# Mixture-of-experts loop: gathered rows cast on ScalarE and VectorE and transposed by DMA three tiles ahead, with the last experts' weights staged in another order

**Profiler page.** How to read it: one execution, slowest core, us unless ns; L and a number is a source line. 1 busy time by engine, 2 the same in 40 slices (tenths; PEclk the granted TensorE clock), 3 DMA queues, 4 the chain that set the end, 5 groups by cost and what they waited for, 6 DMA issues and landing times.

```text
span 500.6 us, 7944 instructions
## 1 busy us (share of the span) xinstructions
PE 384.5 (77%) x2353; PEld 266.9 (53%) x2362; DVE 253.3 (51%) x471; ACT 227.2 (45%) x378; POOL 214.7 (43%) x212
## 2 busy tenths in 40 slices
PE   0545677857776852614799999999999999999981
PEld 0543554744674631612465566666666666666650
DVE  4695995697577376386856622222222222222220
ACT  1392596367487864161285333333333333333320
POOL 2347737536664125003053645444444444444321
PEclk9977678779969865555999999999999999999996
DMA  6873167614601742914667454444444444444333
GB/s 253 333 280 145 52 251 278 238 43 155 224 17 42 257 178 84 363 79 126 224 182 235 71 98 87 85 84 84 84 84 84 84 84 84 84 83 84 63 43 42
DMA packets 19461, 68.20 MB, mean 136 GB/s; under 512 B 2480, under 2 KB 2480, under 8 KB 15472
## 3 DMA queue, kind: packets, MB, share of 16 engines
q0 software_dynamic: 8736, 20.45, 22.8%
q1 hardware_dynamic: 7008, 40.13, 21.6%
q10 hardware_dynamic: 3696, 7.34, 3.8%
HBM read 49.04 MB, written 18.87 MB: 136 GB/s over the span
## 4 chain that ended last, share of the span: by engine, by line
PE 50%; DVE 21%; POOL 10%; DMA 7%; ACT 6%; issue 4%; POOLq 0%; SPq 0%; DVEq 0%; ACTq 0%
PE pH L1332 25%; PE pY L1349 13%; POOL xn L374 6%; DVE w_lo L489 5%; PE pA L1316 3%; DMA x_in<-x_t 3%; DMA w_stage<-wexp 2%; PE pB L1340 2%; DVE r_st L665 1%; POOL w_hi L411 1%; ACT xn L885 1%; DVE y_tmp L657 1%; PE pY L1256 1%; POOL r_rstd L418 1%; DVE x_st L498 1%
## 5 line engine op out<-in xcount | busy, mean ns | idle before, releaser
L1332 PE MATMUL pH<-w_hi,first_space 128*128 x624 | 147.4, 315 | 4.0 <-DVE first_space L814 4.0
L1332 PE MATMUL pH<-w_lo,first_space 128*128 x312 | 98.2, 315 | 0.0
L1332 PEld LDWEIGHTS pH<-w_hi,first_space 128*128 128x128 f16 x624 | 61.4, 98 | 36.6 <-issue 5.9
L1349 PE MATMUL pY<-w_hi,first_space 128*128 x234 | 76.0, 379 | 1.5 <-DVE first_space L825 1.5
L820 DVE SCALAR_TENSOR_TENSOR csc_bc<-pH,first_space 128x352 f32<-128x352 f32 x39 | 20.4, 524 | 93.9 <-ACT first_space L1071 93.9
L1071 ACT ACTIVATE first_space<-pH 128x352 f32<-128x352 f32 x39 | 18.1, 464 | 105.5 <-PE pH L1332 101.1
L448 POOL DMA_INDIRECT rows<-x_in,turn_ix x33 | 56.7, 1717 | 16.8 <-issue 16.8
L825 DVE TENSOR_TENSOR first_space<-pB,first_space 128x384 f16<-128x384 f32 x39 | 21.7, 558 | 64.2 <-ACT first_space L1075 64.2
L1081 ACT ACTIVATE x_in<-pY,y_tmp 128x512 f32<-128x512 f32 x39 | 26.8, 687 | 56.2 <-PE pY L1349 54.9
L452 POOL COPY turn_ix<-y_tmp 128x2 uint32 (+1 forms) x34 | 7.4, 217 | 91.9 <-ACT x_in L1081 49.1
L1349 PE MATMUL pY<-w_lo,first_space 128*128 x117 | 44.3, 379 | 0.0
(11 more groups left out here) (202 smaller groups left out, 698.1 us busy)
## 6 DMA issues: line engine op xcount, KB each, us to landing
w_stage<-wexp SPq DMA_DIRECT2D x12, 1088.0 KB, 5.5
w_hi<-w_turned SPq DMA_DIRECT2D x4, 1024.0 KB, 6.0
w_hi<-w_t SPq DMA_DIRECT2D x4, 1024.0 KB, 7.0
w_hi<-x_t SPq DMA_DIRECT2D x4, 1024.0 KB, 5.8
rows<-w_hi ACTq DMA_DIRECT2D x4, 1024.0 KB, 4.8
x_in<-x_t SPq DMA_DIRECT2D x3, 1024.0 KB, 6.9
xn_rows<-w_lo ACTq DMA_DIRECT2D x3, 1024.0 KB, 8.0
w_hi<-wexp SPq DMA_DIRECT2D x2, 1088.0 KB
```

Source lines behind the costliest of these rows:

```text
L1332: last = pe.matmul(pH[part][:, 0:H], xs[:, k, :], weights(ws, e, lo, lo + H), start=(k == 0 and m == 0), stop=(k == KD - 1 and m == 2))
L1349: last = pe.matmul(pY[0][:, :], hs[:, k, :], weights(ws, e, lo, lo + D), start=(k == 0 and m == 0), stop=(k == KH - 1 and m == 2))
```

**Timings so far.**

| | before |
|---|---|
| median of 3 runs | 498.56 us (496.22 to 502.35) |
| the profiled execution's own time | 502.35 us |
| its span in the profile | 500.6 us |
| PE busy | 384.5 us (77%) |
| DVE busy | 253.3 us (51%) |
| ACT busy | 227.2 us (45%) |
| POOL busy | 214.7 us (43%) |
| four identity products for the rows, all tiles (L1316) | x156, 23.9 us |
| accumulating DMAs in the loop (L448) | x33, 1717 ns each on GpSimd |
| gathers in the loop (L444) | x33, 1026 ns each on GpSimd |

**Reference program.**

```python
x = x + jnp.tanh(g_xattn[0]) * _L0_xattn_ref(_layernorm(x), fside_BxS2xS2_0, ctx_1024)
x = x + jnp.tanh(g_ffn[0]) * _L0_ffn_ref(_layernorm(x), Wg, W1, W2, W3)

def _L0_ffn_ref(x, Wg, W1, W2, W3):
    scores = jnp.einsum('btd,ed->bte', x, Wg)
    topk_s, topk_i = jax.lax.top_k(scores, 2)
    probs = jax.nn.softmax(topk_s, axis=-1)
    w = jnp.einsum('btk,btke->bte', probs, onehot(topk_i))
    for e in range(8):
        h = silu(x @ W1[e].T) * (x @ W2[e].T)
        y = y + w[..., e:e + 1] * (h @ W3[e].T)
    return y
```

**Modification.** The four identity products per tile are gone. ScalarE casts the gathered rows from SBUF to a float16 half, VectorE makes the other half, both untransposed, side by side in one of three buffers of 128 x 1024 float16. SyncE then issues one transposing DMA per tile, SBUF to SBUF (256 KB), into one of three buffers that TensorE reads as the left operand of `up`. Casting runs three tiles ahead of `up` (`XG` = 3), gathering six tiles ahead (`AHEAD` = 6, before 5). The weights of experts 3, 4 and 7 get staging places of their own; 3 is loaded and split earlier, 7 and 6 are loaded from ScalarE's queue, and the splits of 5, 7 and 6 are done a half at a time after the tiles 0 to 5, with 7 before 6. The accumulating DMAs, their order and their waits on each other stay as they are.

```diff
--- before.py
+++ after.py
...
-HIGH_BEFORE = {2: 5, 3: 6, 5: 7}
-LOW_BEFORE = {1: 4, 3: 5, 4: 6, 6: 7}
+SPLITS = (0, 1, 2, 3, 4, 5, 7, 6)
+HIGH_AFTER = {1: (7, 0), 2: (7, 1), 3: (6, 0), 4: (6, 1)}
+LOW_AFTER = {0: (5, 0), 1: (5, 1), 2: (7, 0), 3: (7, 1), 4: (6, 0), 5: (6, 1)}
...
+        XG = 3
+        AHEAD = 2 * XG
+        id_pitch = NT + 2
         gather_id = y_tmp[:, 0, NT:2 * NT].bitcast(U32)
-        add_id = y_tmp[:, 0, 2 * NT:3 * NT].bitcast(U32)
+        add_id = y_tmp[:, 0, NT + AHEAD + id_pitch:2 * NT + AHEAD + id_pitch].bitcast(U32)
...
-        x_hi = inv_bc[:, :].bitcast(F16)[:, 0:D].rearrange("p (k m) -> p k m", k=KD)
-        x_lo = inv_bc[:, :].bitcast(F16)[:, D:2 * D].rearrange("p (k m) -> p k m", k=KD)
+        x_parts = [xqT[:, 0:2, :].rearrange("p k m -> p (k m)").bitcast(F16),
+                   xqT[:, 2:4, :].rearrange("p k m -> p (k m)").bitcast(F16), inv_bc[:, :].bitcast(F16)]
+        turned = [a_flat[:, 0:D].bitcast(F16), a_flat[:, D:2 * D].bitcast(F16), xn[:, XG, :].bitcast(F16)]
+        xT = [m.rearrange("p (k m) -> p k m", m=P) for m in turned]
...
-        late_stage = [w_hi[:, E - 1, :].bitcast(F32), w_lo[:, E - 1, :].bitcast(F32)]
-        OTHER_STAGE = (READY + 1, READY + 3)
+        own_stage = {3: [w_lo[:, 4, :].bitcast(F32), w_hi[:, 5, :].bitcast(F32)],
+                     4: [w_hi[:, 7, :].bitcast(F32), w_lo[:, 7, :].bitcast(F32)],
+                     7: [w_hi[:, 6, :].bitcast(F32), w_lo[:, 6, :].bitcast(F32)]}
+        SHARED = [e for e in SPLITS if e not in own_stage]
 
         def stage_of(e):
 
-            return late_stage if e in OTHER_STAGE else [w_stage[0][:, :], w_stage[1][:, :]]
+            return own_stage[e] if e in own_stage else [w_stage[0][:, :], w_stage[1][:, :]]
...
+        STAGED_THERE = {4: 3, 5: 3, 7: 4, 6: 7}
+
+        def split_no(e, n):
+
+            return 2 * SPLITS.index(e) + n + 1
+
+        def load_w(eng, e):
+            if e == 3:
+                eng.wait_ge(s["a_s"], T * B)
+            elif e == 4:
+                eng.wait_ge(s["x_out_s"], 16 * B)
+                eng.wait_ge(s["router"], B)
+            elif e == 7:
+                eng.wait_ge(s["xn2_out_s"], 16 * B)
+            for n, (lo, hi) in enumerate(PIECES):
+                if e in SHARED[1:]:
+                    eng.wait_ge(s["wlo_s"], split_no(SHARED[SHARED.index(e) - 1], n))
+                eng.dma_start(stage_of(e)[n], wexp[e, :, lo:hi]).then_inc((wl_own[e] if e in wl_own else wl)[n], 16)
...
-            load_w(2)
+            load_w(sp, 3)
+            load_w(sp, 2)
 
             wait(sp, "xn2_s", T * B)
             sp.dma_start(xn2_rows[(B - 1) * S:B * S, :].rearrange("(t p) d -> p t d", p=P), xn2).then_inc(s["xn2_out_s"], 16)
-            for e in range(READY, E):
-                load_w(e)
+            load_w(sp, 5)
+            load_w(sp, 4)
+
+
+            for t in range(NT):
+                sp.wait_ge(s["x_lo_s"], t + 1)
+                if t >= XG:
+                    sp.wait_ge(s["up"], t - XG + 1)
+                sp.dma_start_transpose(xT[t % XG], x_parts[t % XG]).then_inc(xT_s[t % XG], 16)
...
             for t in range(AHEAD):
                 if t >= XG:
-                    g.wait_ge(s["pXt"], t - XG + 1)
+                    g.wait_ge(s["x_lo_s"], t - XG + 1)
...
-                    g.wait_ge(gathered[j], (i + 2) * 16)
+                    g.wait_ge(s["x_lo_s"], t + AHEAD - XG + 1)
...
-            def low_x(t):
+            def low_x(t, j):
                 v.wait_ge(s["x_hi_s"], t + 1)
-                v.tensor_tensor(x_lo[:, :, :].rearrange("p k m -> p (k m)"), pA[0][:, :],
-                                x_hi[:, :, :].rearrange("p k m -> p (k m)"), ALU.subtract).then_inc(s["x_lo_s"], 1)
-
-            def tile(t, more=True):
+                v.tensor_tensor(x_parts[j][:, D:2 * D], xg[:, j, :], x_parts[j][:, 0:D], ALU.subtract
+                                ).then_inc(s["x_lo_s"], 1)
+
+            def tile(t, j, more=True):
                 v.wait_ge(s["gate_s_s"], t + 1)
                 wait(v, "pTt", t)
                 v.scalar_tensor_tensor(out=h[:, 0:H], in0=pH[1][:, 0:H], scalar=1.0 / WSCALE, in1=gate_s[:, :],
                                        op0=ALU.mult, op1=ALU.mult).then_inc(s["h_ready"], 1)
                 if more:
-                    low_x(t + 1)
+                    low_x(t + XG, j)
                 v.wait_ge(s["h_hi_s"], t + 1)
                 v.tensor_tensor(h_lo[:, :, :].rearrange("p k m -> p (k m)"), pB[0][:, 0:HP],
                                 h_hi[:, :, :].rearrange("p k m -> p (k m)"), ALU.subtract).then_inc(s["h_lo_s"], 1)
-
-            low_x(0)
-            split_low(READY)
+                if isinstance(t, int) and t in LOW_AFTER:
+                    split_low_piece(*LOW_AFTER[t])
+
+            split_low(3)
+            for t in range(XG):
+                low_x(t, t)
             for n_v, src in enumerate((p_hi[:, :, :], prob_lo)):
                 prob_b = src.rearrange("p k i -> p (k i)").rearrange("p (j a) -> p j a", a=1).to_broadcast([P, J, NT])
                 last = v.tensor_tensor(prob_entry[:, :, n_v, :], in_tile, prob_b, ALU.mult)
             last.then_inc(s["table_free"], 1)
-            tile(0)
+            split_low(4)
+            tile(0, 0)
             v.wait_ge(s["table"], 2)
             step(v.tensor_copy(tab[:, 1:3, :], pY[1][:, 0:2 * NT].rearrange("p (v t) -> p v t", v=2)))
 
             step(v.tensor_tensor(slot_w, tab[:, 1, :], tab[:, 2, :], ALU.add))
             v.wait_ge(s["gate_t_s"], 1)
             v.tensor_scalar(slot_w, slot_w, gates_t[:, 1:2], 1.0 / WSCALE, ALU.mult, ALU.mult).then_inc(s["idx_s"], 1)
-            for t in range(1, E - 1):
-                if t in LOW_BEFORE:
-                    split_low(LOW_BEFORE[t])
-                tile(t)
-            with v.Fori(E - 1, NT - 1) as t:
-                tile(t)
-            tile(NT - 1, more=False)
+            for t in range(1, PEELED * XG):
+                tile(t, t % XG)
+            turns = (NT - XG) // XG
+            with v.Fori(PEELED, turns) as i:
+                for j in range(XG):
+                    tile(i * XG + j, j)
+            for t in range(turns * XG, NT):
...
+            split_high(3)
             act.wait_ge(s["used_s"], 1)
             act.wait_ge(s["rt"], GAP_STEP)
             act.activation(ex, gap, ACT.Exp).then_inc(s["exp_s"], 1)
-            split_high(READY)
-            split_high(READY + 1)
-
-            def high_x(t):
-                act.wait_ge(s["pXt"], t + 1)
-                act.activation(x_hi[:, :, :].rearrange("p k m -> p (k m)"), pA[0][:, :], ACT.Copy).then_inc(s["x_hi_s"], 1)
+            load_w(act, 7)
+            split_high(4)
+
+            def high_x(t, j, turn):
+                act.wait_ge(gathered[j], (turn + 1) * 16)
+                wait(act, xT_s[j], turn * 16)
+                act.activation(x_parts[j][:, 0:D], xg[:, j, :], ACT.Copy).then_inc(s["x_hi_s"], 1)
...
-            high_x(0)
+            for t in range(XG):
+                high_x(t, t, 0)
+            split_high(5)
             gate(0)
-            high_x(1)
+            high_x(XG, 0, 1)
             high_h(0)
             act.wait_ge(s["idx_s"], 3)
-            turns = NT // XG - 1
-            for i in range(PEELED):
-                for j in range(1, XG + 1):
-                    t = i * XG + j
-                    if t in HIGH_BEFORE:
-                        split_high(HIGH_BEFORE[t])
-                    gate(t)
-                    high_x(t + 1)
-                    weigh(t - 1, j - 1, i * 16 if i else None)
-                    high_h(t)
-            with act.Fori(PEELED, turns) as i:
+
+            def turn(i):
                 for j in range(1, XG + 1):
                     t = i * XG + j
                     gate(t)
-                    high_x(t + 1)
-                    weigh(t - 1, j - 1, i * 16)
+                    if not isinstance(t, int) or t + XG < NT:
+                        high_x(t + XG, j % XG, i + j // XG + 1)
+                    weigh(t - 1, j - 1, i * 16 if not isinstance(i, int) or i else None)
                     high_h(t)
+                    if isinstance(t, int) and t in HIGH_AFTER:
+                        split_high_piece(*HIGH_AFTER[t])
+                    if isinstance(t, int) and t == 2:
+                        load_w(act, 6)
...
-            def turn_x(t, j, count):
-                pe.wait_ge(gathered[j], count)
-                wait(pe, "x_lo_s", t)
-                for k in range(KD):
-                    last = pe.transpose(pA[0][:, k * P:(k + 1) * P], xg[:, j, k * P:(k + 1) * P], ident[:, :])
-                last.then_inc(s["pXt"], 1)
-
             def weights(half, e, lo, hi):
                 return half[:, bass.ds(e, 1), lo:hi].rearrange("p a n -> p (a n)")
 
-            def up(t, e):
-                pe.wait_ge(s["x_lo_s"], t + 1)
+            def up(t, e, j, turn):
+                pe.wait_ge(xT_s[j], (turn + 1) * 16)
```

(94 more changed lines are left out.)

**Forecast.** TensorE bounds the loop before; after, the chain of accumulating DMAs at 6.10 us a tile. Gains of 6 and 4 us, start even, make 10, less 7 for new traffic: 495 us, between 481 and 514.

**Outcome.** The kernel now needs 3.1% more time.

| | before | after |
|---|---|---|
| median of 12 runs each | 499.27 us (494.82 to 503.8) | 513.72 us (509.26 to 521.72) |
| ratio after / before | | 1.0308, 95% interval 1.0261 to 1.0355 |
| the profiled execution's own time, its span | 502.35 us, 500.6 us | 517.04 us, 515.3 us |
| PE busy | 384.5 us | 369.1 us |
| packets under 512 B on the DMA queues | 2480 | 43664 |

The medians are over all runs; single runs of every kernel came out over 1.5% above its fastest, and the ratios with their intervals leave those out.

What follows compares the result with a forecast made beforehand.

Steps and rivals of the forecast that it cites:

- adds landing 0.6 us later: Tile loop, strongest opposite case: slow or queue-holding transposing DMAs delay each add, 6.7 us a tile, kernel about 512 us.
- the start of the loop as even: Loop start: two casts and a DMA replace TensorE for first rows, against earlier, halved splits; no net change.
- the 10 us that the prediction expected of the loop: Tile loop: 6 us from 33 tiles and 4 us from the last six, before the cost of new traffic.
- the splits being done in halves: Loop start: splits coming in halves were set against the longer way of the first rows; no separate size.
- it is split sooner: Loop start: expert 3's earlier split was set against the longer way of the first rows; no separate size.
- need 6.10 us a tile: Tile loop: successive accumulating DMAs, 5.39 us to the waiting copy, next at 412.69, set this pace whatever TensorE does.
- The four identity products were priced rightly: Tile loop, TensorE: they hold 0.44 us of 6.28 us a tile; removal leaves 5.84, worth 17 us over 39 tiles.
- 0.18 us a tile: Tile loop: gain kept for each of 33 tiles once the chain of adds binds, 6 us.
- a faster tail: Last six tiles: row numbers read without the copy, about 5.4 us each, 4 us more gained.
- adds that land 0.2 us later: Tile loop: a 256 KB transpose per tile beside add and gather delays adds, costing 8 us over 39 tiles.

**Why the prediction was wrong.**

It said 495 us, a little under the time before, and the kernel took 513.7 us, 1.031 (1.026 to 1.036) times the time before. The time lies just inside the range of 481 to 514 us and close to the 512 us that the prediction named for adds landing 0.6 us later; that is luck, as the adds of the steady loop landed no later and the time was lost elsewhere.

**The main cause, the load of one expert's weights beside transposing DMAs.** The step that failed was the sentence that took the start of the loop as even: it set a longer way of the first rows against earlier splits, and put at nothing the weights that are still being loaded when the transposing DMAs begin. The changed kernel loads the 2.2 MB of weights of expert 6, which is split last, from ScalarE's queue at 255.8 us, when SyncE's queue moves transposing DMAs. The pieces took 29.5 us to land (5.5 in the kernel before), and the gather issued beside them was waited for until 27.7 us after its issue. ScalarE, VectorE and TensorE stood for 23.3, 23.4 and 20.3 us, and the three tiles around it took 46.3 us against 20.7 before. This was shown in three ways. Without that load, whose expert then computes with wrong weights, the three tiles took 26.8 us and the kernel 491.1 to 499.3 us in four runs; with plain copies of the same bytes in place of the transposing DMAs, so that the rows stay unturned, 28.4 and 498.3 us; with all work kept and only the load put in line with the transposing DMAs on SyncE's queue, which also issued it 5 us sooner, 27.7 and 498.4 us, 0.998 (0.993 to 1.002) times the kernel before. So the load and the transposing DMAs in flight together are worth 18 to 20 us of the three tiles, more than the whole loss of 14.5 us.

With the load in line the kernel is still not faster by the 10 us that the prediction expected of the loop. In the profiles, the way from ScalarE's table load to the last tile is 2.2 us shorter than before: tiles 1 to 3 gained 3.5 us and tiles 7 to 38 8.8 us, but the start lost 3.0 and tiles 4 to 6 7.1.

**Why the wait went through to TensorE.** ScalarE casts three tiles ahead, in the middle of its work for the tile at hand. A late gather then stops the tile at hand, although its rows are needed three tiles later. With the load put in line, ScalarE still stood 5.7 us for that gather and the tile took 10.2 us. The gather was late in every kernel with the change: even with the load left out it was waited for until 9.3 us after its issue. Putting the cast behind the other work of its tile moved the wait to the next tile's gate: that tile took 9.3 us, and the three tiles 28.5.

**The clock.** After the long wait of the changed kernel TensorE ran at half speed for a while. Windows of the changed kernel (us, PE, PEld, DVE, ACT, POOL busy, granted clock, DMA share, GB/s):

```profile
262.00:265.00 3.00, 3.00 (x21) 1.80 (x19) 0.00 (x0) 0.00 (x0) 1.83 (x3) 1.00 1.05 75
...
275.00:280.00 5.00, 0.00 (x0) 0.00 (x0) 0.00 (x0) 0.00 (x0) 0.00 (x0) 0.50 0.58 161
...
286.00:289.00 3.00, 3.00 (x8) 1.14 (x7) 2.52 (x3) 1.50 (x3) 1.82 (x2) 0.50 1.18 89
```

The granted clock was 1.00 (2.4 GHz) while TensorE worked, 0.50 (1.2 GHz) in the idle stretch and still 0.50 when work came back at 285.4 us. The output product of nine matmuls then went from 285.36 to 289.17, 3.81 us, against 1.94 us in the steady loop. From 292 us on the granted clock was 1.00 again. The lost 1.9 us are part of the 46.3.

**The order of the splits.** The up product of tile 6 waits for the splits of all experts up to 6, and 6 is split last, after tile 5. That tile took 11.8 us in the changed kernel, 11.6 with the load put in line, and 6.25 us with the splits of expert 6 a tile earlier as well; but 3.4 us of the 5.4 came back in the two tiles before. The prediction also counted on the splits being done in halves. Tiles 1 to 3 did fall from 21.6 to 18.1 us, and the four identity products are worth only 1.3 us of these 3.5; whether halves, order or the casts ahead gave the other 2.2 was not separated.

**The start.** The first rows now pass two casts and a DMA before the first product. First the kernel before, then the changed one (TensorE; then VectorE, ScalarE and TensorE):

```profile
229.98 1.12 PE L1316 MATMUL pA<-ident,xn 128*128 128x128 f32 x4 [5.01 <-DMA xn<-xn_rows,y_tmp]
232.67 0.47 PE L1332 MATMUL pH<-w_hi,first_space 128*128 x1 [1.57 <-DVE first_space L814]
```

```profile
227.73 2.42 DVE L511 SCALAR_TENSOR_TENSOR w_lo<-w_hi 128x2176 f16<-128x2176 f32 x1
228.33 0.63 ACT L1100 ACTIVATE first_space<-xn 128x512 f16<-128x512 f32 x1 [10.41 <-DMA xn<-xn_rows,y_tmp]
230.07 0.68 DVE L840 TENSOR_TENSOR first_space<-xn,first_space 128x512 f16<-128x512 f32 x1
...
234.72 0.47 PE L1363 MATMUL pH<-w_hi,a 128*128 x1 [11.44 <-DMA a<-first_space]
```

From the first use of the gathered rows to the first product are 6.4 us instead of 2.7. Some 4.0 us of them lie between the end of the second cast and the product, while the DMA runs, and 1.1 us between the two casts, as VectorE was still at the low split of expert 3: that it is split sooner, which the prediction counted as a gain, stood in the way here. From ScalarE's table load for the exponential to the first transposes of `h` are 32.3 us instead of 29.3 (32.2 to 32.4 in all five experiments). With plain copies it is 32.4 us too, so the 3 us don't come from the transposing. The prediction had called this even: 3.0 us lost.

**The chain of adds.** The prediction held that the accumulating DMAs need 6.10 us a tile whatever TensorE does. That was too long: in the changed kernel two adds follow in 5.82 us, and from an add's start to the copy that waits for its landing are 5.11 us where 5.39 were read before. One interval isn't a floor. The kernel before shows shorter ones itself, here 5.39 us from add to add:

```profile
306.63 1.59 POOL L448 DMA_INDIRECT rows<-x_in,turn_ix  x1 [0.53 <-issue]
...
312.02 1.59 POOL L448 DMA_INDIRECT rows<-x_in,turn_ix  x1 [0.54 <-issue]
```

Its copies of row numbers waited more for ScalarE's weighing, which follows on TensorE's product (15 times, 41.5 us from 300 to 490 us), than for an add to land (11 times, 26.0 us). TensorE stayed the bound in the changed kernel (187.3 of 190 us busy).

**The gain of the steady loop.** The four identity products were priced rightly: the tiles written out one by one fall from 6.28 to 5.85 us. Inside the hardware loop of three tiles they take 5.90, 5.93 and 6.35 us, while before they took 6.28, 6.29 and 6.32; over tiles 7 to 38 the mean goes from 6.31 to 6.02 us, 9.2 us in all. The forecast of 10 us from 0.18 us a tile and a faster tail was near in size, but for another reason.

**The new traffic.** The prediction feared adds that land 0.2 us later. They didn't: the median from issue to landing is 4.8 us before and after (300 to 490 us), although the DMA engines went from 46% to 75% busy. The harm of the traffic was in one meeting with a large load, not in the steady loop. The Trainium skill says in "DMA: Bandwidth & Descriptors", section "Issuing engines are not separate DMA queues", that DMAs started by the scalar, sync or gpsimd engine run on the same 16 DMA engines and interleave. The trace agrees: beside a load of ScalarE's queue and a transposing DMA of SyncE's a gather of GpSimd's was waited for until 27.7 us after its issue, against 9.3 us in the kernel without the load.

**What stays open.** A transposing DMA differs from the plain copy in two things at once: it transposes, and it moves its 256 KB in 1056 packets (26400 over 25), where the plain copy has 144 (3319 over 23). Which of the two makes the load beside it hold each engine for 14.5 instead of 6.1 us was not separated. Nor was it found why the gather of tile 6 takes 9.3 us even without the load, when the gathers of the kernel before landed in 4.2 us (median). One tile in three takes 0.4 us longer in the hardware loop; once in each turn of three tiles TensorE stands about 0.3 us before an up product without waiting for anything that the profile shows (0.33 us at 398.23), which is most of it, but why it stands was not found.

**What to carry to other kernels.**

Before a DMA of another kind is added to a loop, look for the stretches in which large loads are still in flight, and keep the two from meeting: here the same load in the transposing DMAs' own queue landed in 6.3 us, and from another queue beside them in 29.5 us. An engine that works ahead inside its own in-order stream turns a late input for a later tile into a wait of the present one, so prefetched work needs slack for its inputs as well. A saving per tile must be set against the first tiles, where one stall of 20 us outweighs 0.3 us on each of 39.

**What the runs showed of the hardware.**

A transposing DMA of 256 KB, SBUF to SBUF, held the DMA engines 2.5 times as long as a plain one. SyncE's queue, 330 to 480 us, first in the changed kernel (25 transposing DMAs):

```profile
q1 hardware_dynamic: 26400, 6.56, 28.1%
```

and with plain copies in their place (23 DMAs):

```profile
q1 hardware_dynamic: 3319, 6.04, 10.5%
```

Each held every engine for 1.69 us (28.1% of 150 us, over 25) against 0.68 us, which is 155 against 383 GB/s. The Trainium skill says in "Advanced Engine Details and Errata", section "X-Bar Transpose (TRN2)", that transpose DMAs are as fast as regular ones and expects 350 to 400 GB/s. The trace does not agree for this shape, a 128 x 1024 float16 tile beside gathers and adds; the plain copy alone reaches that figure. Still this cost the steady loop nothing that shows: tiles 7 to 38 took 192.69 us with transposing DMAs and 192.68 us with plain copies.
